# Cross-attention and a ternary FFN: a batch begun one iteration sooner, and row maxima turned by one transpose

### Which function is being tuned?

```python
def softmax_attention(x, ctx):                 # 8 batches, 256 tokens, 256 columns, 16 heads of 16
    q, k, v = layernorm(x) @ Wq + bq, ctx @ Wk + bk, ctx @ Wv + bv      # split into heads
    attn = softmax(einsum('bhqd,bhkd->bhqk', q, k) * 16 ** -0.5)
    return einsum('bhqk,bhkd->bhqd', attn, v) @ Wo + bo
x = x + softmax_attention(x, ctx)
scale = maximum(act_scale, 1e-5)
xi = clip(round(layernorm(x) / scale), -127, 127)
x = x + (xi * scale) @ (ternary_weight - 1).T + bf
```

### Which lines change?

The iteration begins at -3 instead of -2. `fore` (i+3) now has its layernorm statistics and the cut of its context (`ctx_h`, `ctx_t`, now two buffers each). `prep` gets k at slots 1 and 2 and q at slots 4 and 6, and its small k stack is sent before its small q stack. v moves from slots 15 and 1 to slots 8 and 9 of the iteration before it is used. The other steps move by a slot or two. The maxima of a turn, 8 heads x 2 halves of 128 tokens, are turned by one transpose to 16 rows of 128 instead of two transposes to 8 rows of 256. The loop over iterations 2 to 5 is written out, and the three `w*_cut` buffers become one.

```diff
 SHARED = (
-    (("v", 1), ("norm1", -1), ("onT", -1), ("k", 2), ("y", -1)),
+    (("k", 2), ("norm1", -1), ("onT", -1), ("v", 1), ("y", -1)),
...
-FIRST, LAST = -2, BATCHES + 1
-LOOP = (2, 6)
+FIRST, LAST = -3, BATCHES + 1
+ATTENDED = {5: 0, 10: 1, 14: 2}
+TAKEN = {6: 0, 11: 1, 15: 2}
...
+    for n in range(FIRST, LAST + 1):
+        iteration(Batch(n))
...
-        ctx_h, ctx_t = sb("ctx_h", [P, DT, SEQ], F32R), sb("ctx_t", [P, DT, SEQ], F32R)
+        ctx_h, ctx_t = two("ctx_h", [P, DT, SEQ], F32R), two("ctx_t", [P, DT, SEQ], F32R)
...
-        negmax = sb("negmax", [P, TURNS, ST, TURN])
-        shift_hi = sb("shift_hi", [TURN, TURNS, SEQ], BF16)
+        negmax = sb("negmax", [P, TURNS, TURN, ST])
+        shift_hi = sb("shift_hi", [ST * TURN, TURNS, P], BF16)
...
                 if prep.exists():
+                    small_stack("k", ksm, K_PARTS, 0, prep)
+                    small_stack("k", ksm, K_PARTS, 1, prep)
                     small_stack("q", qsm, Q_PARTS, 0, prep)
                     small_stack("q", qsm, Q_PARTS, 1, prep)
                 if new.exists():
                     shift_rows(new, 0)
-                if prep.exists():
-                    small_stack("k", ksm, K_PARTS, 0, prep)
-                    small_stack("k", ksm, K_PARTS, 1, prep)
...
 # VectorE
+                    if s == 0 and prep.exists():
+                        prep_shift(prep)
+                    if s == 0 and fed.exists():
+                        residual_sums(fed)
...
+                    if s == 4 and prep.exists():
+                        hi_part("k", prep)
+                    if s == 4 and last.exists():
                         normalise(last, 0)
-                    if s == 4 and prep.exists():
-                        context_cut(prep)
-                    if s == 4 and last.exists():
+                    if s == 5 and last.exists():
                         normalise(last, 1)
...
+                    if s == 10 and fore.exists() and not starts(fore):
+                        context_cut(fore)
...
-                    if s == 11 and prep.exists():
-                        hi_part("k", prep)
+                    if s == 12 and fore.exists():
+                        prep_sums(fore)
...
+                        if starts(fore):
+                            context_cut(fore)
+                            weight_parts("k", wk_s, wk_t, wk_in)
...
 # TensorE
-                for s in range(ST):
-                    last = nc.tensor.transpose(ps[f"max{g}"][0:TURN, s * P:(s + 1) * P], negmax[:, g, s, :], ident[:])
-                last.then_inc(filled[f"max{g}"], 1)
+                nc.tensor.transpose(ps[f"max{g}"][0:ST * TURN, 0:P], negmax[:, g].rearrange("p h s -> p (h s)"),
+                                    ident[:]).then_inc(filled[f"max{g}"], 1)
...
-                    if s == 1 and new.exists():
-                        project_tokens("v", (ctx_h, ctx_t), (wv_h, wv_t), 1, i)
+                    if s in (1, 2) and prep.exists():
...
+                        project_k(s - 1, i, prep)
...
+                    if s == 2 and prep.exists():
+                        pe.wait_ge(xn_made, ST * (prep.n + 1))
+                        turn("xnT", lambda t, d: xn[:, t, d * P:(d + 1) * P], ident, ps["xnT"][:], i)
...
-                    if s in (6, 7) and prep.exists():
+                    if s in (4, 6) and prep.exists():
...
-                        project("q", wq_s, xnT, s - 6, i)
-                    if s == 6 and last.exists():
+                        project("q", wq_s, xnT, s // 2 - 2, i)
...
-                    if s in (8, 9) and prep.exists():
...
-                        project_k(s - 8, i)
...
+                    if s in (8, 9) and new.exists():
...
+                        project_tokens("v", (ctx_h[new.par], ctx_t[new.par]), (wv_h, wv_t), s - 8, i)
...
-                    if s == 15 and prep.exists():
...
-                        project_tokens("v", (ctx_h, ctx_t), (wv_h, wv_t), 0, i + 1)
```

More of the change, by code:

```diff
@@ L102 @@
 S_BANKS = 3
[L105 to L110, removed]
 def starts(b):
-    return isinstance(b.n, int) and b.n == 0
+    return b.n == 0
 def ahead(b):
-    return isinstance(b.n, int) and b.n == 1
+    return b.n == 1
 def ends(i):
-    return isinstance(i.n, int) and i.n == BATCHES
+    return i.n == BATCHES
 def late_outputs(b):
-    return isinstance(b.n, int) and b.n == BATCHES - 2
+    return b.n == BATCHES - 2
 def is_split(b):
-    return not isinstance(b.n, int) or b.n < BATCHES - 1
-FIRST, LAST = -2, BATCHES + 1
-LOOP = (2, 6)
+    return b.n < BATCHES - 1
+FIRST, LAST = -3, BATCHES + 1
+ATTENDED = {5: 0, 10: 1, 14: 2}
+TAKEN = {6: 0, 11: 1, 15: 2}
 def filled_before(kind, i):
@@ L149, in filled_before, with schedule @@
     return next((e for e in earlier if e[1].exists()), None)
[L152 to L163, removed]
+def schedule(iteration):
+    for n in range(FIRST, LAST + 1):
+        iteration(Batch(n))
 def build(nc, x, ctxT, wq, bq, wk, bk, wv, bv, wo, bo, wfT, bf, act_scale, out):
@@ L186, in build @@
         wo_h, wo_t = (sb(n, [P, DT, DIM], F32R) for n in ("wo_h", "wo_t"))
-        wk_cut, wv_cut, wo_cut = (sb(n, [P, DT, DIM]) for n in ("wk_cut", "wv_cut", "wo_cut"))
+        w_cut = sb("w_cut", [P, DT, DIM])
         wf_i = sb("wf_i", [P, DT, DIM], I32)
@@ L345, in shift_rows @@
                 heads = slice(g * TURN, (g + 1) * TURN)
-                sp.dma_start(qst[b.par][CORE:CORE + 1, heads, :], shift_hi[:, g, :]).then_inc(shift_in[g], 16)
-                sp.dma_start(qst[b.par][CORE + 1:CORE + 2, heads, :], shift_lo[:, g, :]).then_inc(shift_in[g], 16)
+                for row, part in ((CORE, shift_hi), (CORE + 1, shift_lo)):
+                    sp.dma_start(qst[b.par][row:row + 1, heads, :], part[:, g, :]).then_inc(shift_in[g], 16)
             def iteration(i):
[L350 to L354, removed]
+                new, last, prep, fore, fed = i + 1, i + -1, i + 2, i + 3, i + -2
+                if fore.exists() and fore.n > 1:
+                    sp.wait_ge(ctx_t_made, new.n + 1)
+                    sp.dma_start(ctx_s[fore.par][:], ctx_d[:, :, fore.n]).then_inc(ctx_in[fore.par], 16)
                 if new.exists():
@@ L459, in iteration @@
                         nc.gpsimd.tensor_tensor(x2b[:, s], x2[:, s], bf_s[:], op=ALU.add).then_inc(x2b_made, 1)
+                if prep.exists():
+                    mid_part("k", prep)
+                    lo_part("k", prep)
+                    mid_part("q", prep)
+                if last.exists() and is_split(last):
+                    on_tail(last)
+                if starts(prep):
+                    zeros_for_q()
+                    zeros_for_k()
+                if prep.exists():
+                    lo_part("q", prep)
+                if starts(new):
+                    pool.wait_ge(lo_made["q"], 2)
+                    ones()
+                if fore.exists():
+                    if starts(fore):
+                        power(ve1, ve1_made, rstd1_made, rstd1, fore)
+                    context_tail(fore)
                 if last.exists():
@@ L467, in iteration @@
                         nc.gpsimd.tensor_tensor(xbo[:, s], x_s[:, last.n, s], attn_bias[:], op=ALU.add).then_inc(xbo_made, 1)
[L468 to L484, removed]
+                if fore.exists() and not starts(fore):
+                    power(ve1, ve1_made, rstd1_made, rstd1, fore)
+            schedule(iteration)
         @block.scalar
@@ L530, in context_head @@
             def context_head(b):
-                wait(act, filled["v"], b.n)
+                wait(act, filled["v"], b.n - 1)
                 act.wait_ge(ctx_cut_made, b.n + 1)
-                nc.scalar.activation(ctx_h[:], ctx_cut[:], ACT.Copy).then_inc(ctx_h_made, 1)
+                nc.scalar.activation(ctx_h[b.par][:], ctx_cut[:], ACT.Copy).then_inc(ctx_h_made, 1)
             def on_head(b):
@@ L570, in iteration @@
                         project_out("q", bq_s, prep)
+                    if s == 8 and last.exists():
+                        copy_out("onT", onT[:].rearrange("p t s -> p (t s)"), ps["onT"][:], onT_made, last)
+                    if s == 8 and starts(prep):
+                        weight_head("v", wv_h)
                     if s == 9 and fed.exists():
@@ L573, in iteration @@
                                  ps["xqT"][:, 0:DT * SEQ // 2].bitcast(BF16), xqT_made, fed)
[L574 to L577, removed]
                     if s == 10 and new.exists():
                         shift_first(new, 0)
[L580 to L587, removed]
+                    if s == 10 and last.exists() and is_split(last):
+                        if starts(last):
+                            weight_head("o", wo_h)
+                        on_head(last)
+                    if s == 11 and new.exists():
+                        values(new)
+                    if s == 13 and fore.exists():
+                        if starts(fore):
+                            weight_head("k", wk_h)
```

(86 more changed lines are left out.)

136 lines of the change are left out of this document (47 added, 89 removed).

### Where does the old version spend its time?

The page is one execution under the profiler, slowest core; times in us unless marked ns, Lnnn a source line. Parts: engine busy times, 40 slices in busy tenths (PEclk is TensorE's granted clock), DMA queues, the critical chain, the costliest instruction groups (busy, mean ns, idle before and its releaser), DMA issues.

```text
span 228.6 us, 5240 instructions
## 1 busy us (share of the span) xinstructions
PE 196.0 (86%) x1663; PEld 138.0 (60%) x1667; DVE 171.1 (75%) x409; ACT 132.0 (58%) x283; POOL 116.4 (51%) x125
## 2 busy tenths in 40 slices
PE   7874885899499997999799969997999879888881
PEld 2552663577367764787577847785777656645540
DVE  5872779547938793898799969987999598654583
ACT  2441231587338953886499639964895567796111
POOL 7758258226632495347654855487449502430530
PEclk9999798899859997999999999999999999999997
DMA  6999928979992999396699588877986684100111
GB/s 177 297 309 163 185 64 113 146 119 117 151 100 57 123 115 147 68 125 107 153 133 121 106 172 126 104 116 170 126 119 94 152 124 57 46 1 3 46 46 46
DMA packets 29954, 27.11 MB, mean 119 GB/s; under 512 B 3568, under 2 KB 29936, under 8 KB 29936
## 3 DMA queue, kind: packets, MB, share of 16 engines
q1 hardware_dynamic: 29936, 26.89, 71.9%
HBM read 5.77 MB, written 2.10 MB: 34 GB/s over the span
## 4 chain that ended last, share of the span: by engine, by line
PE 41%; DMA 18%; DVE 14%; SPq 10%; ACT 7%; issue 6%; POOL 2%; DVEq 0%; ACTq 0%; POOLq 0%
DMA ksm<-kp 15%; PE ps_m L908 8%; PE ps_s L880 6%; SPq L333 6%; PE ps_t L896 6%; PE ps_m L830 6%; PE ps_m L840 5%; DVE negmax L669 4%; PE ps_m L926 4%; SPq L346 2%; SPq L347 2%; ACT xn L523 2%; ACT qf L495 2%; DMA qst<-shift_lo 2%; DVE qp L656 2%
## 5 line engine op out<-in xcount | busy, mean ns | idle before, releaser
L669 DVE TENSOR_REDUCE negmax<-ps_s 128x2 f32<-128x512 f32 x128 | 85.1, 684 | 30.8 <-PE ps_s L880 30.5
L592 ACT ACTIVATE probs<-ps_t 128x512 f32<-128x512 f32 x128 | 74.2, 592 | 42.8 <-PE ps_t L896 42.5
L880 PE MATMUL ps_s<-ksm,qsm 112*128 112x256 bf16 x256 | 50.5, 282 | 15.2 <-DMA ksm<-kp 13.6
L896 PE MATMUL ps_t<-qst,kst 98*128 98x256 bf16 x256 | 50.7, 281 | 3.5 <-DMA qst<-shift_lo 2.5
L880 PEld LDWEIGHTS ps_s<-ksm,qsm 112*128 112x128 bf16 x256 | 24.7, 101 | 22.8 <-issue 10.6
L908 PE MATMUL ps_m<-probs,vx 128*32 128x256 f32 x512 | 35.1, 393 | 1.2 <-ACT probs L592 1.1
L896 PEld LDWEIGHTS ps_t<-qst,kst 98*128 98x128 bf16 x256 | 19.8, 100 | 22.0 <-issue 11.3
L418 POOL TENSOR_TENSOR rstd<-ve,half_neg 128x2 f32<-128x2 f32 x16 | 11.1, 696 | 35.2 <-DVE ve L609 35.2
L445 POOL TENSOR_TENSOR onT_t<-onT,onT_cut 128x512 fp32r<-128x512 f32 x7 | 9.1, 1302 | 27.1 <-DVE onT_cut L624 27.1
L908 PEld LDWEIGHTS ps_m<-probs,vx 128*32 128x32 f32 x512 | 13.7, 110 | 14.0 <-issue 8.0
L439 POOL TENSOR_TENSOR ctx_t<-ctx_s,ctx_cut 128x512 fp32r<-128x512 f32 x8 | 10.2, 1276 | 21.9 <-DVE ctx_cut L624 21.9
(11 more groups left out here) (105 smaller groups left out, 363.3 us busy)
## 6 DMA issues: line engine op xcount, KB each, us to landing
qst<-qp SPq DMA_DIRECT2D x48, 128.0 KB, 5.3
kst<-kp SPq DMA_DIRECT2D x48, 128.0 KB, 4.9
qsm<-qp SPq DMA_DIRECT2D x24, 128.0 KB, 4.2
ksm<-kp SPq DMA_DIRECT2D x24, 128.0 KB, 4.2
ctx_s<-in_ctxT SPq DMA_DIRECT2D x8, 256.0 KB, 4.6
out<-x_s SPq DMA_DIRECT2D x7, 256.0 KB, 2.2
x_s<-in_x SPq DMA_DIRECT2D x1, 1536.0 KB, 9.2
x_s<-in_x SPq DMA_DIRECT2D x2, 256.0 KB, 3.4
```

The costliest lines, as they stand in the source:

```text
L592: nc.scalar.activation(probs[:, s % RING, :], ps_t[s % 2][:].rearrange("p k q -> p (k q)"), ACT.Exp, scale=SCALE).then_inc(exp_done, 1)
L669: nc.vector.tensor_reduce(negmax[:, h // TURN, s, h % TURN:h % TURN + 2], scored[:], axis=AX.X, op=ALU.max, negate=True).then_inc(s_read, 1)
L880: last = nc.tensor.matmul(ps_s[filled_bank][:, j, :], qsm[b.par][0:SMALL_ROWS, h, s * P:(s + 1) * P], ksm[b.par][0:SMALL_ROWS, h, :], star ...
L896: last = nc.tensor.matmul(ps_t[h % 2][:, k, :], kst[b.par][0:STACK, h, k * P:(k + 1) * P], qst[b.par][0:STACK, h, :], start=True, stop=True)
```

### How fast was the old version?

| | before |
|---|---|
| median of 3 runs | 233.85 us |
| profiled execution: own time / span | 230.44 us / 228.6 us |
| PE (TensorE) busy | 196.0 us, 86% |
| PEld (weight loads) busy | 138.0 us, 60% |
| DVE (VectorE) busy | 171.1 us, 75% |
| ACT (ScalarE) busy | 132.0 us, 58% |
| POOL (GpSimd) busy | 116.4 us, 51% |
| mean granted clock of TensorE | 0.956 |
| DMA of the kernel's queue, share of 16 engines | 71.9% |
| chain of waits, by engine | PE 41%, DMA 18%, DVE 14%, SPq 10%, ACT 7%, issue 6% |

### Faster or slower?

Slower: a run takes 4.0% more time than it did.

The changed kernel takes 242.71 us (median of 10 runs, 238.43 to 243.72); the kernel before, run beside it, takes 233.16 us (10 runs, 228.88 to 236.37). The ratio is 1.040, with a 95% interval of 1.022 to 1.057, and the fastest run of the changed kernel is slower than the slowest of the kernel before: the change makes the kernel slower, where 225 us were forecast. The profiled execution took 243.38 us with a span of 241.6 us, so the two traces lie further apart, by 13.0 us, than the medians do, by 9.5.

What follows compares the result with a forecast made beforehand. The prediction took TensorE to bound the kernel, with a stop at each batch boundary. Its terms, -9.9 - 1 - 1.8 + 3 + 1 = -8.7 us, led from 233.85 to about 225 us, range 218 to 232.

Steps and rivals of the forecast that it cites:

- The wait of the first scores for the small k stack: At seven batch boundaries, 13.6 us of TensorE waiting; all but the first batch's 3.7 was to go, giving 9.9 us.
- VectorE's share: In the shortened stage, VectorE's in-order queue was to hold the scores banks more often than 1.6 us, costing 3 us.
- the close second: In the stage from 133.9 to 158 us, VectorE, busy 20.98 of 24.10 us, was to come next after TensorE.
- The waits for shift rows: Before the shifted scores, 2.5 us of waiting behind the same DMA queue; perhaps 1 us of it was to go.
- The transposes: In each turn of the maxima, one transpose of two was to go, 16 x 0.11 = 1.8 us gained.
- The start: At the kernel's start, k's weight cut now stands ahead of q; this was to cost about 1 us.
- The strongest case against it: At every batch, VectorE stalls the scores banks 1.5 us or more, start costs 2: 235 us; no separate chance given.

### Why was the prediction wrong?

The forecast was 225 us against 233.85, a gain of 8.7 us; measured were 242.71 us against 233.16, a loss of 9.5.

**Main cause.** A batch's q and k are copied by DMA into twelve whole stacks and six small ones of 128 KB each; its row maxima follow as shift rows, 8 KB a pair, and its shifted scores cannot start without them. The change issues the small stacks of the next batch sooner and puts both ahead of this batch's first shift rows, where only the small q stack stood before; at the start it issues the copies later. The DMA engines drain a copy in about 1.06 us while the sync engine issues one in 0.64, so 18 copies issued within 17.6 us keep them full, and at the three places where TensorE waits for shift rows they land 6.1 to 6.9 us after their issue; batch 0's had landed in 3.67. TensorE waits 11.3 us for them instead of 2.5. With 4 of the 18 copies left out the changed kernel fell by 12.2 us, to 230.49 us, while the kernel before gained only 3.6 and came to 229.86 us. The difference, 8.6 us, is nearly all of the 9.5 us of loss (by the ratios 3.8% of 4.0%): with 4 copies fewer to issue and to move, the change costs nothing that can be seen. How much of that is the sync engine's issuing and how much the bytes is not separated, but with all 18 copies the sync engine issued batch 0's shift rows as soon as they were made (39.59 us after 39.57), so there it was the landing that grew. It gains nothing either, and that is the other half of the miss, told below.

**The wait of the first scores for the small k stack.** It was to give back 9.9 of 13.6 us. The mechanism was right, and more: 2.1 us are left, for the small q stack of batch 0. What it brought was less. From the first shifted scores of batch 1 to those of batch 6 the kernel before waited 8.6 us for small stacks, and the changed kernel took only 3.2 us less (113.2 us in place of 116.4).

**VectorE's share.** It was put at 3 us in all, for a kernel in which VectorE holds the scores banks longer. The waits of TensorE that the traces put down to VectorE rose by 2.5 us (4.7 to 7.2), close to that; those for a free scores bank rose by 1.1 of them (1.6 to 2.7). But there are more short waits than this term counted. In the stretch from batch 1 to batch 6 new ones come to 5.3 us: 3.0 for VectorE (1.8 for the second part of the shift rows, 1.2 for the quantised rows), 1.5 for ScalarE (v's copy and the transposed outputs), and 0.8 for which the trace names nothing. Against the 8.6 us gained they leave 3.3, about what was measured, though 1.1 us of waits for shift rows went too and the transposes became shorter. The warning that VectorE was the close second was sound; that the other engines' steps would also come late was not in the sum. Each of these waits was read from the traces, and no run took one of them away.

**The waits for shift rows.** They were to fall by 1 us. This is the step that failed. They rose by 8.8. The prediction read the DMA queue as the carrier of one late landing and asked only whether the small stacks would be issued sooner. It didn't ask what they would be in front of. The stretch it rested on, from 134 to 158 us, showed a DMA share of 0.80 at 137 GB/s, and the change moves no more bytes; yet sooner issues closed the pauses in which the shift rows had passed.

**The transposes.** They were to give 1.8 us. With the single transpose alone in the kernel before the time fell from 232.64 to 230.58 us, 2.1 us (ratio 0.983 to 0.996); this term held, as far as that interval tells.

**The start.** It was to cost 1 us. The first scores did begin 1.1 us later (24.7 us against 23.6), so the term holds for what it named; but the first shifted scores began 8.5 us later (46.8 against 38.3). Of these, 5.7 us are a later issue of batch 0's second shift row (40.2 us against 34.5), in which TensorE stands still for 2.75 us ahead of the next batch's projection of k, and 2.8 us are its longer landing. Giving the start its old order made the shift rows ready only 1.5 us sooner, they then took 7.68 us to land, and the time was no better (243.28 us). Sending them ahead of the small q stack brought the first shifted scores to 41.5 us; the kernel took 239.19 us, since it then waited 11.9 us for the small q stacks.

**The strongest case against it.** The prediction named one, VectorE stalling the scores banks until the time came to 235 us. The direction was right, the mechanism was not: the waits for a free scores bank came to 2.7 us in all, far from 1.5 us at every batch. What took the time above 235 us is the DMA engines'.

**The end.** Iteration 6, that of the last batch but one, takes 23.2 us in place of 19.2. It has no batch to prepare. The changed kernel loses that work from slots 1 to 6, the kernel before lost it from slots 4 to 9, so TensorE is through slot 6 after 6.6 us (8.9 before), while the second shift rows of the batch, needed at slot 8, are issued behind six copies of the next whole q stack and land 10.6 us in. Sent ahead of that stack they were in time, and the k stack was waited for 2.9 us instead. The 2.96 us of waiting, and the lower clock that follows (0.56 over the next 6.8 us, where the kernel before had 1.00 in all of this iteration), are not in the prediction at all.

### What carries over to other kernels?

When work is begun sooner, its transfers are too: list what is issued on the DMA engines in one period, how long it takes to drain beside how long it takes to issue, and which small transfer with a close deadline now stands behind it. A pause in the DMA row of the profile can be what keeps such a transfer on time. A quick test is to leave out some of the bytes in both versions: where one gains 12 us and the other 4, moving or issuing them is the cause. And compare the relieved versions with each other: here they were level, which told that the forecast gain was missing too.

### What did the runs show of the hardware?

- A second queue did not let 8 KB pass a backlog of 128 KB copies. With the shift rows issued from ScalarE, the last took 6.53 us to land at batch 0 (6.50 from the sync engine), and both kernels became slower: from 242.71 to 247.19 us, and from 233.43 to 241.02 with no run under 238.85.
- Copies from SBUF to SBUF in packets of 1,024 bytes drained at 119 to 124 GB/s with the DMA share at 1.14 to 1.16. The share, which adds up the times of all packets, can be above 1, and a share of 1.00 and one of 0.80 carried the same 138 and 137 GB/s; so it is no measure of the bytes moved.
- Some operations of VectorE became longer when they were moved. Cutting the context took 417 ns on average before and 951 ns after, with the same operands. In the changed kernel's timeline one of them stands beside a GpSimd operation:

```profile
37.33 1.16 POOL L402 TENSOR_TENSOR qp<-qf,qp 128x512 bf16<-128x512 f32 x1
37.47 1.30 DVE L600 TENSOR_SCALAR ctx_cut<-ctx_s 128x512 int32<-128x512 int32 x1
```

  It ends 0.28 us after GpSimd's does. The Trainium skill describes this in "SBUF — State Buffer", section "SBUF: two separate sides": VectorE's two-port operations and GpSimd take one pair of ports in turn, for a whole instruction. The trace agrees as far as this pair goes. On the other side the cast of q fell from 882 to 418 ns, so VectorE's total hardly moved (171.1 to 173.5 us).
- The granted clock was low during and after a stop: it was 0.54 in the 6 us in which TensorE was busy for 0.78 us, and still 0.50 in the 4.9 us of matmuls that followed. In iteration 6 a stop of 2.96 us was followed by 6.8 us at 0.56. A wait thus has a tail beyond its own length.
